# Splitting an expert's 176 inner features as 128 + 48 instead of 88 + 88 in the down products

## The edit

The activation is no longer transposed as 88 + 88 features. The first block holds features 0 to 127; the second holds features 128 to 175 twice, at partitions 0 to 47 and 64 to 111, with zeros between. The remainder of the second block overwrites its upper half, so that one product over 128 rows gives hi and lo of the 48 against one part of the weights. The down weights are laid out alike, the 48 loaded twice, with three transfers for two experts instead of one.

```diff
-            act_of = at(scope, "act_of", [P, 2, INNER], F32)
-            silu_even = at(scope, "silu_even", [P, INNER], F32)
+            act_of = at(scope, "act_of", [P, 2, 2, P], F32)
...
-            silu_of_tile = [silu_even, at(scope, "silu_odd", [P, INNER], F32)]
+            silu_of_tile = [mask[:, 0:INNER], at(scope, "silu_odd", [P, INNER], F32)]
...
-            return raw[0:HALF_INNER, i % RAW, :].rearrange("p (e k n) -> p e k n", e=2, k=2)
+            return raw[:, i % RAW, :].rearrange("p (k e n) -> p e k n", e=2, k=2)
...
-                    sp.dma_start(raw[0:HALF_INNER, i % RAW, :].rearrange("r (k n) -> r k n", n=HID),
-                                 down_rows[first * INNER:(first + 2) * INNER, :].rearrange("(k r) n -> r k n", r=HALF_INNER)).then_inc(raw_in[i % RAW], 16)
+                    rows = down_rows[first * INNER:(first + 2) * INNER, :].rearrange("(e r) n -> r e n", r=INNER)
+                    sp.dma_start(dn_piece(i)[:, :, 0, :], rows[0:P]).then_inc(raw_in[i % RAW], 16)
+                    for at in (0, P // 2):
+                        sp.dma_start(dn_piece(i)[at:at + LAST_INNER, :, 1, :], rows[P:INNER]).then_inc(raw_in[i % RAW], 16)
...
-                    tr = nc.tensor.transpose(at_ps[t % 2][0:HALF_INNER, k, :], act_of[:, t % 2, k * HALF_INNER:(k + 1) * HALF_INNER], ident[:, :])
+                    tr = nc.tensor.transpose(at_ps[t % 2][:, k, :], act_of[:, t % 2, k, :], ident[:, :])
...
-                n = 0
-                for k in range(2):
-                    for as_, ws in PASSES:
-                        mm = nc.tensor.matmul(yt_ps[t % 2], aT[0:HALF_INNER, t % 2, as_, k, :], w_dn[0:HALF_INNER, e, ws, k, :].rearrange("p e n -> p (e n)"),
-                                              start=(n == 0), stop=(n == 5))
-                        n += 1
+                for n, (as_, ws, k) in enumerate(((1, 0, 0), (0, 1, 0), (0, 1, 1), (0, 0, 1), (0, 0, 0))):
+                    mm = nc.tensor.matmul(yt_ps[t % 2], aT[:, t % 2, as_, k, :], w_dn[:, e, ws, k, :].rearrange("p e n -> p (e n)"),
+                                          start=(n == 0), stop=(n == 4))
...
-                nc.scalar.activation(aT[0:HALF_INNER, t % 2, 0], at_ps[t % 2][0:HALF_INNER], ACT.Copy).then_inc(at_hi, 1)
+                nc.scalar.activation(aT[:, t % 2, 0], at_ps[t % 2], ACT.Copy).then_inc(at_hi, 1)
...
-                nc.vector.scalar_tensor_tensor(act_of[:, t % 2, :], silu_of_tile[t % 2][:, :], csel[:, t % 4:t % 4 + 1], gu_ps[t % 2][:, 1, :],
-                                               ALU.mult, ALU.mult).then_inc(act_ok, 1)
+                halves = act_of[:, :, 1, :].rearrange("p s (k n) -> p s k n", k=2)
+                if t == 0:
+                    nc.vector.memset(halves[:, :, :, LAST_INNER:], 0.0)
+                silu, up, by = silu_of_tile[t % 2], gu_ps[t % 2][:, 1, :], csel[:, t % 4:t % 4 + 1]
+                nc.vector.scalar_tensor_tensor(act_of[:, t % 2, 0, :], silu[:, 0:P], by, up[:, 0:P], ALU.mult, ALU.mult)
+                twice = [P, 2, LAST_INNER]
+                nc.vector.scalar_tensor_tensor(halves[:, t % 2, :, 0:LAST_INNER], silu[:, P:INNER].unsqueeze(1).to_broadcast(twice), by,
+                                               up[:, P:INNER].unsqueeze(1).to_broadcast(twice), ALU.mult, ALU.mult).then_inc(act_ok, 1)
...
-                nc.vector.tensor_tensor(aT[0:HALF_INNER, t % 2, 1], at_ps[t % 2][0:HALF_INNER], aT[0:HALF_INNER, t % 2, 0].bitcast(F32), ALU.subtract).then_inc(at_lo, 1)
+                half = slice(P // 2, P)
+                nc.vector.tensor_tensor(aT[:, t % 2, 1, 0], at_ps[t % 2][:, 0, :], aT[:, t % 2, 0, 0].bitcast(F32), ALU.subtract)
+                nc.vector.tensor_tensor(aT[half, t % 2, 0, 1], at_ps[t % 2][half, 1, :], aT[half, t % 2, 0, 1].bitcast(F32), ALU.subtract).then_inc(at_lo, 1)
```

More of the change, by code:

```diff
@@ L43 @@
 GU = 2 * INNER
-HALF_INNER = INNER // 2
+LAST_INNER = INNER - P
 W_GU = 2 * KC * GU
@@ L167, in build @@
             w_all = at(scope, "w_all", [P, EXPERTS, W_EXPERT], F32R)
-            act_of = at(scope, "act_of", [P, 2, INNER], F32)
-            silu_even = at(scope, "silu_even", [P, INNER], F32)
-            at(scope, "above_act_of", [P, BELOW_SHARED + 2048 + 8192 + 4096 - EXPERTS * W_EXPERT - 3 * INNER], F32)
+            act_of = at(scope, "act_of", [P, 2, 2, P], F32)
+            at(scope, "above_act_of", [P, BELOW_SHARED + 2048 + 8192 + 4096 - EXPERTS * W_EXPERT - 4 * P], F32)
             out_of = at(scope, "out_of", [P, 4, HID], F32)
@@ L292, in parts_of @@
             if kind == "dn":
-                return [(w_dn[0:HALF_INNER, first:first + 2].rearrange("p e s k n -> p s e k n"), dn_piece(i))]
+                return [(w_dn[:, first:first + 2].rearrange("p e s k n -> p s e k n"), dn_piece(i))]
             return [(w_gu[:, e, :, :, :, off:off + m], gu_piece(i)[:, c, :, :, col:col + m]) for e, off, c, col, m in gu_parts(first, n[0])]
@@ L340, in raw_piece, with loads_of @@
             return raw[:, i % RAW, :].rearrange("p (c n) -> p c n", c=splits[i][2])
+        def loads_of(i):
+            return 3 if i >= FIRST_AT and not SHARED_AT <= i < EXPERTS_AT and expert_piece(i)[0] == "dn" else 1
         def raw_landed(i):
-            return 16 * (i // RAW + 1)
+            return 16 * sum(loads_of(j) for j in range(i % RAW, i + 1, RAW))
         def norm1(b):
@@ L932, in split_hi @@
                     if kind == "dn":
-                        to = nc.scalar.activation(w_dn[0:HALF_INNER, first:first + 2, 0], dn_piece(i), ACT.Copy)
+                        to = nc.scalar.activation(w_dn[:, first:first + 2, 0], dn_piece(i), ACT.Copy)
                     else:
@@ L1208, in split_lo @@
                     if kind == "dn":
-                        at = w_dn[0:HALF_INNER, first:first + 2]
+                        at = w_dn[:, first:first + 2]
                         to = nc.vector.tensor_tensor(at[:, :, 1], dn_piece(i), at[:, :, 0].bitcast(F32), ALU.subtract)
```

## The computation

```python
H, E, I, Is = (256, 16, 176, 704)
def _silu_and_mul(gu):
    g, u = jnp.split(gu, 2, axis=-1)
    return jax.nn.silu(g) * u
...
topk_w, topk_ids = jax.lax.top_k(routing_weights, TOP_K)
def body(acc, ew):
    w13_e, w2_e, e = ew
    coef = jnp.sum(jnp.where(topk_ids == e, topk_w, 0.0), axis=-1)
    h = _silu_and_mul(x @ w13_e.T)
    acc = acc + (h @ w2_e.T).astype(jnp.float32) * coef[:, None]
    return (acc, None)
...
out = shared + sparse_out.astype(x.dtype)
```

## Where the time went without the edit

| | before |
|---|---|
| median of 3 runs | 458.0 us (453.24 to 460.82) |
| profiled execution, its own time | 458.9 us |
| its span in the profile | 457.1 us |
| mean granted TensorE clock | 0.968 |
| TensorE busy | 407.4 us, 89% |
| VectorE busy | 293.3 us, 64% |
| ScalarE busy | 268.7 us, 59% |
| GpSimd busy | 302.8 us, 66% |

### Its profile

How to read it: one execution, slowest core, us unless ns; L and a number is a source line. 1 busy time by engine, 2 the same in 40 slices (tenths; PEclk the granted TensorE clock), 3 DMA queues, 4 the chain that set the end, 5 groups by cost and what they waited for, 6 DMA issues and landing times.

```text
span 457.1 us, 9101 instructions
## 1 busy us (share of the span) xinstructions
PE 407.4 (89%) x2545; PEld 362.8 (79%) x2545; DVE 293.3 (64%) x1041; ACT 268.7 (59%) x759; POOL 302.8 (66%) x247
## 2 busy tenths in 40 slices
PE   4798799999989998999999999999989999999500
PEld 3596688899979897989989888878879899999500
DVE  3577686456875768765776735669879566666226
ACT  3456657677768765677577751733776555665300
POOL 1485677848566659778798963655468677777713
PEclk9999999999999999999999999999999999999855
DMA  7592079999950001000001341365696778877584
GB/s 246 205 326 76 1 248 349 336 339 340 339 170 25 1 24 37 18 21 28 25 14 39 105 132 53 101 211 147 185 253 126 127 130 131 131 131 107 62 243 135
DMA packets 55448, 65.30 MB, mean 143 GB/s; under 512 B 3560, under 2 KB 48744, under 8 KB 55400
## 3 DMA queue, kind: packets, MB, share of 16 engines
q1 hardware_dynamic: 47096, 54.04, 38.9%
q0 software_dynamic: 8304, 10.69, 14.6%
HBM read 29.09 MB, written 35.62 MB: 142 GB/s over the span
## 4 chain that ended last, share of the span: by engine, by line
PE 54%; DVE 13%; ACT 9%; issue 8%; DMA 7%; POOL 5%; SPq 1%; POOLq 0%; ACTq 0%; DVEq 0%
PE bank L685 7%; PE bank L651 7%; PE bank L588 6%; PE bank L709 6%; PE bank L492 5%; DMA sums<-out_of,ids 5%; PE bank L662 5%; PE bank L557 3%; ACT probs L974 3%; PE bank L531 2%; PE bank L546 2%; PE bank L571 2%; ACT work L954 2%; ACT probs L972 2%; PE bank L697 2%
## 5 line engine op out<-in xcount | busy, mean ns | idle before, releaser
L1727 POOL DMA_INDIRECT sums<-out_of,ids x47 | 77.7, 1653 | 28.6 <-ACT out_of L1116 16.4
L1692 POOL TENSOR_TENSOR probs<-probs,rsum 128x768 f32<-128x768 f32 x32 | 47.1, 1471 | 43.2 <-DVE rsum L1254 43.1
L588 PE MATMUL bank<-wo,oT 128*128 128x256 f32 x256 | 60.8, 380 | 0.0
L685 PE MATMUL bank<-w_all,xT 128*128 x282 | 56.9, 337 | 1.8 <-DVE xT L1449 0.7
L1670 POOL TENSOR_TENSOR work<-work,sinT 128x512 f32<-128x512 f32 x32 | 43.0, 1344 | 13.3 <-DVE w_all L1220 5.3
L588 PEld LDWEIGHTS bank<-wo,oT 128*128 128x128 f32 x256 | 46.6, 190 | 5.5
L492 PE MATMUL bank<-hT,wq 128*128 128x256 f32 x360 | 49.9, 288 | 0.2 <-DVE work L1228 0.2
L685 PEld LDWEIGHTS bank<-w_all,xT 128*128 128x128 f32 x282 | 44.3, 188 | 4.1 <-issue 3.7
L492 PEld LDWEIGHTS bank<-hT,wq 128*128 128x128 f32 x360 | 45.2, 191 | 1.5 <-issue 0.7
L709 PE MATMUL bank<-w_all,aT 88*128 x282 | 45.2, 296 | 0.0
L1675 POOL TENSOR_TENSOR qT<-work 128x512 f32<-128x512 f32 x32 | 43.5, 1360 | 2.5
(11 more groups left out here) (199 smaller groups left out, 964.0 us busy)
## 6 DMA issues: line engine op xcount, KB each, us to landing
x_rows<-blank SPq DMA_DIRECT2D x4, 4968.0 KB, 36.8
x_of_tile<-x_rows SPq DMA_DIRECT2D x47, 138.0 KB, 2.6
raw<-gate_up_dram SPq DMA_DIRECT2D x10, 512.0 KB
sums<-blank SPq DMA_DIRECT2D x3, 1152.0 KB, 8.0
summed<-sums SPq DMA_DIRECT2D x12, 256.0 KB, 5.4
raw<-down_dram SPq DMA_DIRECT2D x8, 352.0 KB
raw<-wq_dram SPq DMA_DIRECT2D x4, 512.0 KB
wo<-wo_dram SPq DMA_DIRECT2D x4, 512.0 KB, 8.4
```

What stands on the lines that cost most here:

```text
L588: mm = nc.tensor.matmul(y_ps[:, t, :], oT[:, j, t * P:(t + 1) * P], wo[:, 2 * p + j, :], start=(p == 0 and j == 0 and t == 0), stop=(p == ...
L685: mm = nc.tensor.matmul(gu_ps[t % 2], xT[:, t % 2, xsel, kc, :], w_gu[:, e, ws, kc, :, :].rearrange("p e g n -> p (e g) n"), start=(k == 0 ...
L1692: nc.gpsimd.tensor_tensor(e, e, by, ALU.mult).then_inc(norm_ok, 1)
L1727: nc.gpsimd.indirect_dma_start(sums_d[t % SUMS][:, :], bass.IndirectOffsetOnAxis(ids[:, t % IDS:t % IDS + 1], 0), out_of[:, t % 4, :], Non ...
```

## On the chip

The kernel now needs 0.53% more time.

| | before | after |
|---|---|---|
| median of 22 runs | 457.95 us | 459.25 us (457.36 to 462.64) |
| ratio to before, 95% interval | | 1.0053 (1.0027 to 1.0078) |
| profiled execution, its own time | 458.9 us | 459.9 us |
| its span | 457.1 us | 458.1 us |
| VectorE busy | 293.3 us | 313.5 us |

The kernel became slower by half a per cent, 2.4 us by the ratio (0.0053 of 458.0). The ratio takes only executions within 1.5% of each kernel's fastest, which leaves out five of the 22 before (four of 460.35 to 460.98 us and one of 2313 us) and none after, and so it lies further from 1 than the two medians, which are 1.3 us apart. One down product in six is gone and nothing was gained.

The account below looks back on a forecast made before the run. Scatter-add waits were taken to bound the expert stage to about 357 us, then TensorE alone to about 427 us. Sum: 458.0 - 4.0 (down products) + 0.5 (first tiles) = 454.5 us, range 450.5 to 459.5.

Parts of the forecast that it names:

- the gain that the sum rests on: Expert stage: one of six down products removed, 0.12 us off each of the 33 tiles bound by TensorE, 4.0 us in all.
- The price of a product: Down products on TensorE: the remaining ones move 256 columns as before, so each was priced the same, 0.12 us.
- nearly a microsecond of room should swallow this in the steady tiles: Steady tiles: engines run one tile ahead of TensorE, so VectorE's added work, 0.36 us a tile, should stay hidden.
- In the 14 tiles before them I expect nothing: First 14 tiles of the expert stage: no gain expected, since adds that land late set their pace.
- 0.5 us taken back: First tiles: 0.5 us lost because VectorE also splits weights and down pieces load more bytes by three transfers for one.
- the chain of waits ran through the scatter-adds: Expert stage up to about 357 us: an add takes 6.27 us to land before VectorE takes the next tile's row.
- 0.36 us a tile: VectorE's added work: 0.21 us for the product split in two, perhaps 0.15 us for the remainder split in two.
- The prediction's way to slower: VectorE's 0.36 us on the path in all 47 tiles, less 0.12 saved: 469 us; slower by over 2% got 0.04.
- The three transfers with more bytes: Down-weight loads in the first tiles: three transfers for one, with more bytes, priced within the 0.5 us lost there.

## Review

### Why the prediction was wrong

The forecast was a small gain, 458.0 to 454.5 us; the kernel became slower by a ratio of 1.0053 (1.0027 to 1.0078), 457.95 to 459.25 us. That the time still lies inside the range given, 450.5 to 459.5 us, is no merit of the mechanism, since the gain that the sum rests on did not come.

The main cause is VectorE's added work in every tile: one product of silu, up and coefficient became two, and one remainder of the transposed activation became two. With the five down products, the new layout and the new loads kept, and VectorE doing one product and one remainder as before, the kernel took 456.4 us, at 0.9973 (0.993 to 1.0017) of before. VectorE's part is thus worth the difference of the two ratios, 0.008 or some 3.7 us; by the ends of the two intervals it can be as little as 0.5 us and as much as 6.8. In one trace each, the expert stage from the first to the last start of the gate/up products took 101.66 us before, 102.84 after, and 98.41 with VectorE's work as before.

- The price of a product was right: one product over 128 rows takes 0.12 us like one over 88, five take 0.60 us for 0.72, and the fastest tiles came every 2.00 us instead of 2.12.
- The step that failed by the most is "nearly a microsecond of room should swallow this in the steady tiles": VectorE's longer work was to stay hidden there and 4.0 us to be gained, and 0.57 us were. From the 16th tile's start to the 46th's, 30 steps, the kernel took 63.55 us before, 63.07 after, and 60.84 with VectorE's work as before, so there VectorE's work took 2.2 of the 2.7 us that five products gave. Half of the 30 steps came close to 2.00 us, the others took 2.04 to 3.14; with VectorE's work as before 28 of them were below 2.035. The prediction shows no row for its room. In the trace before, a gate/up started 1.91 us after VectorE had ended the last remainder ahead of it (391.73 to 393.64), and after, 1.43 (387.79 to 389.22). That so much of this time is no room, because TensorE's queue must still take in the down products and read the next expert's number in it, is argued and not shown: reading the number a tile sooner brought 21 steps below 2.035 instead of 15, without a time that can be told from after.
- "In the 14 tiles before them I expect nothing", with 0.5 us taken back, was too small. The way to the 15th tile grew by 1.75 us, from 34.00 to 35.75. VectorE also splits the weights there and was busy for 17.88 of 21 us before; after it was busy for 20.41, and with its work as before the way took 33.63 us. That the chain of waits ran through the scatter-adds there did not mean that VectorE had room: it was next in line, and by the seventh tile TensorE waited 0.78 us for it.
- The size of VectorE's work was read from durations, 0.36 us a tile. By starts it was 0.59: in the first tiles VectorE's round for one tile took 2.99 us against 2.40. Of this 0.24 is the split into more operations, and it alone, put into the kernel before with its six products, cost nothing: 458.1 us at 1.0001 (0.9965 to 1.0036). The other 0.35 us comes from the second remainder running over partitions 64 to 127: with it moved to partitions 0 to 127 the round fell to 2.64 us, while writing it elsewhere than over its input changed nothing. The trace of after shows the loss at three places: the remainder itself starts 0.30 us after the one before it instead of 0.20, the operation behind it 0.32 instead of 0.20, and the next one that reads from PSUM (the banks that hold TensorE's results) 0.12 us later than it did. The Trainium skill has a rule for it, which it calls a model, on its page "VectorE: DVE Perf Modes", in "Two Vector instructions with no wait between them": an instruction whose input or output starts in another group of 32 partitions than the last one from or into that memory is held until all earlier ones have finished. The trace agrees at all three places, which are the ones that the rule gives here. By the rule the three holds could have been foreseen, though the page gives no cost for them.
- The prediction's way to slower, VectorE's work onto the path in all 47 tiles for 469 us, had the right engine and far too high a price: a net loss of 11 us where 2.4 were measured. Part of the work stayed hidden, as the kernel before with the split work showed.
- The three transfers with more bytes were not what filled VectorE: with one transfer as before the kernel took 458.3 us at 1.0022 (0.9981 to 1.0063), with VectorE busy for 20.36 of the 21 us and the seventh tile just as late. A share of theirs of up to 0.7 us in the first 15 tiles stays open.

What stays open: even with VectorE's work as before, the measured gain is 0.3% with an interval that reaches past no gain, where 4.0 us were forecast and the trace's stage is 3.25 us shorter; the landing of the adds still delayed single tiles there. How much of the loss in whole time the 0.35 us alone make up was not resolved: with the remainder moved to partitions 0 to 127 the kernel took 459.15 us at 1.0013 (0.9987 to 1.0039), so without them the change gained nothing that shows either. And the size of the loss itself is uncertain: the kernel that differs from after only in where the second remainder is written, and keeps its three delays, came out at 1.0018 (0.9986 to 1.005).

### What to carry to other kernels

A product saved on the busiest engine is worth what the next engine leaves of it: look at that engine's busy share in the very stretch, here 17.88 of 21 us, before its work is made longer. Count an engine's work by the distances between starts, not by durations, and keep a chain of VectorE operations on one starting partition: one operation on the upper half delayed three starts a tile, 0.35 us in all. And show a row for any room that is to swallow added work: the microsecond assumed here did not swallow it.

### What the runs showed of the hardware

- VectorE's operations overlapped by 0.07 to 0.09 us where they started at the same partition; one that started at partition 64 lost this overlap ahead of it, behind it, and at the next operation that read from PSUM: starts came 0.10, 0.12 and 0.12 us later. The number of partitions did not matter: remainders over 88 and over 128 partitions ran with starts 0.20 us apart, also where one was written over its own input, and an operation over 64 partitions from partition 0 kept the overlap on both sides.
- A scatter-add of 128 rows took 2.7 to 7.0 us to land, 3.9 in the median, in the kernel before. In the kernel after, with tiles coming every 2.0 us, a landing of 5.59 us held up one tile by 1.1 us (the step of 3.14 us that ends at 372.75).
